# Opening of a four-layer graph kernel: order of the small loads, parts of x, place and lag of the ego products

**Trace summary.** One profiled execution on the slowest core, in us unless ns is written; L12 is line 12 of the kernel. 1 busy time (PEld: TensorE's weight loads), 2 busy tenths in 40 slices (PEclk: granted clock), 3 DMA queues, 4 the chain that ended last, 5 costly groups with the idle time before them and its releaser, 6 DMA issues.

```text
span 1487.7 us, 17934 instructions
## 1 busy us (share of the span) xinstructions
PE 1463.4 (98%) x7901; PEld 628.6 (42%) x7901; DVE 377.6 (25%) x383; ACT 257.2 (17%) x510; POOL 84.2 (6%) x67
## 2 busy tenths in 40 slices
PE   6999999999999999999999999999999999999998
PEld 4555555555555664333333333333333333333332
DVE  6583443454354334110110200000000011101121
ACT  3334343343433452000000000000000000000000
POOL 2210000000000018100000000000000000000000
PEclk9999999999999999999999999999999999999999
DMA  9999999999999998999996787989797848996997
GB/s 331 380 415 394 383 395 384 392 379 396 389 383 367 354 409 319 421 420 420 420 420 217 302 336 294 360 323 317 287 320 275 303 161 336 345 385 228 353 421 305
DMA packets 101777, 522.18 MB, mean 351 GB/s; under 512 B 19228, under 2 KB 19268, under 8 KB 55108
## 3 DMA queue, kind: packets, MB, share of 16 engines
q1 hardware_dynamic: 94612, 519.36, 90.1%
q10 hardware_dynamic: 7088, 1.67, 0.5%
HBM read 414.83 MB, written 106.17 MB: 350 GB/s over the span
## 4 chain that ended last, share of the span: by engine, by line
PE 95%; DMA 4%; DVE 1%; ACT 0%; issue 0%; ACTq 0%; POOL 0%; POOLq 0%; DVEq 0%
PE turned L527 34%; PE acc L527 33%; PE turned L553 12%; PE t_acc L538 12%; DMA staged<-adj_t 3%; PE t_acc L667 1%; PE turned L693 1%; DMA w_in<-in_L_gnn_W_i_dram 0%; PE t_rows L677 0%; PE turned L699 0%; PE acc L579 0%; PE t_acc L601 0%; PE t_rows L601 0%; PE t_rows L592 0%; ACTq L749 0%
## 5 line engine op out<-in xcount | busy, mean ns | idle before, releaser
L741 ACT ACTIVATE staged<-turned 128x512 f32<-128x512 f32 x360 | 183.7, 615 | 251.9 <-PE turned L553 251.4
L875 DVE TENSOR_REDUCE deg_part<-raw 128x4 f32<-128x3072 f32 (+1 forms) x70 | 220.4, 3192 | 0.0
L553 PEld LDWEIGHTS turned<-ident,raw 128*128 128x128 f32 x1600 | 173.6, 140 | 43.3 <-issue 43.3
L553 PE MATMUL turned<-ident,raw 128*128 128x128 f32 x1600 | 191.2, 275 | 0.0
L538 PE MATMUL t_acc<-raw,E 128*64 128x384 f32 (+1 forms) x1120 | 184.4, 474 | 0.0
L527 PE MATMUL acc<-staged,t_cur 128*64 128x512 f32 x720 | 167.7, 601 | 0.1
L527 PE MATMUL turned<-over_last,C 128*64 128x512 f32 x664 | 150.4, 593 | 0.0
L527 PE MATMUL turned<-over_last,R 128*64 128x512 f32 x616 | 139.9, 594 | 0.4 <-DMA over_last<-adj_t 0.4
L538 PEld LDWEIGHTS t_acc<-raw,E 128*64 128x64 f32 x1120 | 79.9, 138 | 103.9 <-issue 98.5
L1049 POOL TENSOR_TENSOR rstd<-rstd,minus_half 128x8 f32<-128x8 f32 (+1 forms) x30 | 44.2, 1474 | 1295.0 <-DVE rstd L866 1295.0
L527 PE MATMUL acc<-over_last,C 128*64 128x512 f32 x416 | 93.9, 593 | 0.0
(11 more groups left out here) (133 smaller groups left out, 804.6 us busy)
## 6 DMA issues: line engine op xcount, KB each, us to landing
over_last<-adj_t SPq DMA_DIRECT2D x177, 1024.0 KB, 8.2
staged<-adj_t SPq DMA_DIRECT2D x93, 1024.0 KB, 9.6
raw<-in_adj_dram SPq DMA_DIRECT2D x60, 1536.0 KB, 15.6
adj_t<-staged SPq DMA_DIRECT2D x60, 1536.0 KB, 12.6
over_wide<-adj_t SPq DMA_DIRECT2D x24, 1024.0 KB, 8.9
raw<-in_adj_dram SPq DMA_DIRECT2D x10, 1024.0 KB, 11.8
adj_t<-over_last SPq DMA_DIRECT2D x8, 1024.0 KB, 8.5
adj_t<-C SPq DMA_DIRECT2D x2, 1024.0 KB, 15.0
```

What stands on the lines that cost most here:

```text
L553: last = nc.tensor.transpose(turned[q % TURN_BANKS][:, a * P:(a + 1) * P], raw_of(g, u // 2 * 2 + b)[:, sub, c * P:(c + 1) * P], ident[:, :])
L741: nc.scalar.activation(turned_into(g, u)[:, i * B:(i + 1) * B], turned[q % TURN_BANKS][:, :], ACT.Copy) \
L875: nc.vector.tensor_reduce(deg_part[:, of(m), g], raw_of(g, m), AX.X, ALU.add).then_inc(deg_summed, 1)
```

**Starting point.**

| what | value |
|---|---|
| median of 3 runs | 1488.74 us |
| profiled execution, own time | 1489.6 us |
| its span in the trace | 1487.7 us |
| TensorE busy (PE) | 1463.4 us, 98% |
| first part of x (2 blocks) in, first VectorE operation | 4.26 us |
| `diag` rows in, first TensorE operation | 6.1 us |
| first load of `adj` rows issued, by the sync queue | 2.76 us |
| from one turning unit's stores to the next, in steady state | 8.1 us |

**Task.**

```python
h = relu(layernorm(x))                                   # R0 in the kernel
# layer 0
u = par_u[0]*par_u[1] * (diag_u[:, None]*h[:2048] @ W_u) + h[:2048]
i = par_i[0]*par_i[1] * (diag_i[:, None]*h[2048:] @ W_i) + h[2048:]
e = concatenate([u, i])                                  # E in the kernel
x = x + layernorm(adj @ (adj.T @ e)) * gamma + beta + h
h = relu(layernorm(x)); x = x + adj @ h                  # layer 1
# layer 2: x + Chebyshev sum with L = adj (three products with adj)
# layer 3: x + relu(a_norm @ (h @ W + b)), a_norm = normalised adj + I
```

**Patch.** The small weights of the opening (`w_in`) are issued by ScalarE's queue after the first GpSimd operation, which now clears `w_in`; the four `par` numbers are loaded by the sync queue instead, with a semaphore of their own, and VectorE waits for them at step 3 and not ahead of the first S. x comes in parts of 1, 2, 3 and 4 blocks in place of 2, 3 and 5, the last behind two loads of `adj` rows in place of one. ScalarE squares block 0 before it copies `diag`. TensorE's step m turns block m, forms products for block m-2 and then multiplies block m itself; VectorE takes a result back at lag 3. ScalarE issues the late weights after one more wait (`made` 3).

```diff
--- before.py
+++ after.py
@@ -29,7 +29,7 @@
 TURN_EARLY = {3: (0, 6), 5: (1, 6), 8: (2, 2)}
 SUMS_WITHIN = {5: 0, 7: 1, 10: 2}
 SUMS_AHEAD = 4
-X_PARTS = [(0, 2), (2, 5), (5, 10)]
+X_PARTS = [(0, 1), (1, 3), (3, 6), (6, 10)]
 PASSES = 5
 STAGED = 3
 EARLY_SLOTS = 1
@@ -286,7 +286,8 @@
         raw_in = [sem(f"raw_in{s}") for s in range(NB)]
         whole_in = [sem(f"whole_in{s}") for s in range(SLOTS)]
         stored = [sem(f"stored{s}") for s in range(STAGED)]
-        early_in = sem("early_in")
+        par_in = sem("par_in")
+        w_loaded = sem("w_loaded")
         late_in = sem("late_in")
         weights_ready = sem("weights_ready")
         x_in = [sem(f"x_in{i}") for i in range(len(X_PARTS))]
@@ -450,12 +451,16 @@
                 sp.dma_start(raw[:, m], adj_v[:, m, :, 0:GW]).then_inc(raw_in[m], 16)
 
             load_x(0)
+            load_x(1)
             sp.dma_start(diag_rows[0:U // P, :], du_d.rearrange("(t p) -> t p", p=P)).then_inc(diag_in, 16)
             sp.dma_start(diag_rows[U // P:NT, :], di_d.rearrange("(t p) -> t p", p=P)).then_inc(diag_in, 16)
-            load_x(1)
+            load_x(2)
+            for i, src in ((0, pu_d), (2, pi_d)):
+                sp.dma_start(par[:, i:i + 2], src.partition_broadcast(P)).then_inc(par_in, 16)
             load_first(0)
-            load_x(2)
-            for m in range(1, NB):
+            load_first(1)
+            load_x(3)
+            for m in range(2, NB):
                 load_first(m)
 
             def store(g, u):
@@ -568,20 +573,19 @@
                         last = nc.tensor.transpose(ego_turning[m % 2][:, i * P:(i + 1) * P],
                                                    S[m % 2][:, 2 * i:2 * i + 2, :].rearrange("p a d -> p (a d)"), ident[:, :])
                     last.then_inc(ego_turned, 1)
-                if 1 <= m <= NB:
-                    r = m - 1
-                    if r == 0:
-                        pe.wait_ge(early_in, 16 * 6)
-                    pe.wait_ge(ego_copied, r + 1)
-                    if r >= 1:
-                        pe.wait_ge(e_ready, r)
-                    for i in range(2):
-                        last = nc.tensor.matmul(ego_product[:, 2 * i:2 * i + 2, :], ego_t[r % 2][:, i * P:(i + 1) * P],
-                                                w_in[:, 0 if r * B < U else 1, :], start=True, stop=True)
-                    last.then_inc(ego_mult, 1)
                 if m >= 2:
                     pe.wait_ge(e_ready, m - 1)
                     products_for_t(0, m - 2)
+                if m < NB:
+                    if m == 0:
+                        pe.wait_ge(w_loaded, 16 * 4)
+                    pe.wait_ge(ego_copied, m + 1)
+                    if m >= 1:
+                        pe.wait_ge(e_ready, m)
+                    for i in range(2):
+                        last = nc.tensor.matmul(ego_product[:, 2 * i:2 * i + 2, :], ego_t[m % 2][:, i * P:(i + 1) * P],
+                                                w_in[:, 0 if m * B < U else 1, :], start=True, stop=True)
+                    last.then_inc(ego_mult, 1)
                 if m in TURN_EARLY:
                     turn_unit(0, TURN_EARLY[m][0], range(TURN_EARLY[m][1]))
 
@@ -741,21 +745,21 @@
                     nc.scalar.activation(turned_into(g, u)[:, i * B:(i + 1) * B], turned[q % TURN_BANKS][:, :], ACT.Copy) \
                         .then_inc(chunk_copied, 1)
 
-            for i, src in ((0, pu_d), (2, pi_d)):
-                act.dma_start(par[:, i:i + 2], src.partition_broadcast(P)).then_inc(early_in, 16)
-            act.wait_ge(made, 2)
+            act.wait_ge(made, 1)
             for i, src in ((0, wu_d), (1, wi_d)):
                 for h in range(2):
-                    act.dma_start(w_in[h * D:(h + 1) * D, i, h * D:(h + 1) * D], src).then_inc(early_in, 16)
-            act.wait_ge(diag_turned, 1)
-            nc.scalar.activation(diag[:, :], t_rows[:, 0:NT], ACT.Copy).then_inc(diag_ready, 1)
+                    act.dma_start(w_in[h * D:(h + 1) * D, i, h * D:(h + 1) * D], src).then_inc(w_loaded, 16)
             for m in range(NB + 2):
                 if m < NB:
                     square(("start", m), R0[:, of(m), :], sq[m % 2][:, 0:SUB, :])
+                if m == 0:
+                    act.wait_ge(diag_turned, 1)
+                    nc.scalar.activation(diag[:, :], t_rows[:, 0:NT], ACT.Copy).then_inc(diag_ready, 1)
                 if m >= 2:
                     copy_ego(m - 2)
                 if m - 2 in TURN_EARLY:
                     copy_unit(0, TURN_EARLY[m - 2][0], range(TURN_EARLY[m - 2][1]))
+            act.wait_ge(made, 3)
             w0123_v = w2_d.rearrange("k i o -> i k o")
             for dst, src in ((w3[0:D, 0:D], w3_d), (w3[D:2 * D, D:2 * D], w3_d),
                              (w0123[0:D, :, :], w0123_v), (w0123[D:2 * D, :, :], w0123_v),
@@ -875,28 +879,29 @@
                 nc.vector.tensor_reduce(deg_part[:, of(m), g], raw_of(g, m), AX.X, ALU.add).then_inc(deg_summed, 1)
 
 
-            for i in range(NB + 4):
+            for i in range(NB + 3):
                 for j, (first, _) in enumerate(X_PARTS):
                     if i == first:
                         dve.wait_ge(x_in[j], 16)
                 if i < NB:
                     centre(("start", i), X[:, of(i), :], of(i), R0[:, of(i), :])
+                if i == 3:
+                    dve.wait_ge(par_in, 16 * 2)
+                    chain.step(nc.vector.tensor_tensor(par[:, 0:1], par[:, 0:1], par[:, 1:2], ALU.mult))
+                    chain.step(nc.vector.tensor_tensor(par[:, 2:3], par[:, 2:3], par[:, 3:4], ALU.mult))
                 if 0 <= i - 1 < NB:
                     variance(("start", i - 1), sq[(i - 1) % 2][:, 0:SUB, :], of(i - 1))
                 if 0 <= i - 2 < NB:
                     m = i - 2
                     chain.step(relu_norm(("start", m), R0[:, of(m), :], of(m), R0[:, of(m), :]))
                     if m == 0:
-                        dve.wait_ge(early_in, 16 * 6)
-                        chain.step(nc.vector.tensor_tensor(par[:, 0:1], par[:, 0:1], par[:, 1:2], ALU.mult))
-                        chain.step(nc.vector.tensor_tensor(par[:, 2:3], par[:, 2:3], par[:, 3:4], ALU.mult))
                         dve.wait_ge(diag_ready, 1)
                     if m >= 2:
                         dve.wait_ge(ego_turned, m - 1)
                     nc.vector.tensor_tensor(S[m % 2], R0[:, of(m), :], over_features(diag[:, of(m)], SUB),
                                             ALU.mult).then_inc(ego_ready, 1)
-                if 0 <= i - 4 < NB:
-                    m = i - 4
+                if 0 <= i - 3 < NB:
+                    m = i - 3
                     dve.wait_ge(ego_mult, m + 1)
                     stt(E[:, of(m), :], ego_product, par[:, 0:1] if m * B < U else par[:, 2:3], R0[:, of(m), :],
                         ALU.mult, ALU.add).then_inc(e_ready, 1)
@@ -1030,11 +1035,11 @@
         def _(pool):
             op = nc.gpsimd
             chain = Chain(pool, pool_step)
+            op.memset(w_in[:, :, :], 0.0).then_inc(made, 1)
             chain.step(op.memset(ident[:, :], 0.0))
             op.affine_select(out=ident[:, :], in_=ident[:, :], compare_op=ALU.not_equal, fill=1.0, base=0,
                              pattern=[[-1, P]], channel_multiplier=1).then_inc(made, 1)
             chain.step(op.memset(w3[:, :], 0.0))
-            op.memset(w_in[:, :, :], 0.0).then_inc(made, 1)
             chain.step(op.memset(minus_half[:, :], -0.5))
             chain.step(op.memset(centring[:, :], 0.0))
             chain.step(op.memset(centring[0:D, 0:D], -1.0 / D))
```

**Estimate beforehand.** TensorE was taken to bound the kernel from its first products at 17.47 us; 2.6 us earlier, less 1.0, plus 1.0 made 2.6 us, mostly lasting. Forecast 1486.1 us, between 1484.8 and 1487.8; a change within 0.2% had 0.60.

**Outcome.** New time over old: 0.9985, so close to no change.

Over 20 runs each, taken together, the kernel after has a median of 1487.01 us (1485.36 to 1489.19) and the kernel before 1488.97 us (1487.65 to 1491.33). The ratio is 0.9985, 95% interval 0.9978 to 0.9992: about 2.2 us shorter, with 1.2 to 3.3 us possible (the two medians lie 1.96 us apart). That is inside the forecast range, and a gain of less than 0.2%. The profiled execution took 1486.9 us, its span is 1485.0 us (1487.7 before).

What follows compares the result with a forecast made beforehand.

Steps and rivals of the forecast that it cites:

- TensorE bounds the kernel from its first products on: From the first products for adj.T @ e at 17.47 us TensorE hardly stops; its largest kind of transfer wait totals 1.5 us.
- The first scaled block begins 2.6 us earlier: VectorE's S of block 0 no longer waits for all six small loads: about 8.5 us instead of 11.09.
- From block 0 to block 2 it takes 1.0 us longer: VectorE's steps to S of block 2 grow from 4.2 to 5.2 us: `par` products 0.4, taking back block 0 0.5, perhaps waiting.
- The ego product moved behind the first products brings 1.0 us: TensorE's 0.99 us ego product leaves the stretch between turning block 2 and the first products; its needed copy is hidden.
- Most of the 2.6 us should last: `adj` loads are issued about 21 us ahead of use; the first, some 1.5 us later, may cost a few tenths.
- the way to a slower time: Late last part of x stalls VectorE at block 6, then TensorE: about 1490 us; slower by over 0.2% had 0.06.

**Why the prediction was right in the whole and where a step of it missed.**

The main cause of the gain, 2.2 us of 1489, is the loads and the waits and ScalarE's order that go with them. Before, VectorE held the scaled block 0 back until the last small weight had landed at 10.6 us, and began it at 11.09 us; after, it begins at 7.70 us. With the loads, parts and waits of the change but the old order and lag the kernel took 1486.57 us against 1489.43 (ratio 0.9984, interval 0.9975 to 0.9993), and with the new order and lag alone 1490.63 (1.0009, interval 0.9999 to 1.0018). The other half of the change, the small `ego` product placed behind the large products and results taken back one step earlier (lag 3), brought nothing that can be measured, or cost something.

Point by point, each step of the forecast in short and then what the runs showed:

- TensorE bounds the kernel from its first products on, so what is taken off their start is the gain. Right about the bound: between the first group and 575 us the two traces run alike to 0.02 us. It took for granted that work behind the start keeps its length, and that failed, below.
- The first scaled block begins 2.6 us earlier, at 8.5 us, when its layer norm and `diag` (landed at 6.5 us) are ready. It was 3.4 us. `diag` landed at 5.2 us, though it stood behind one more part of x, and was copied by 5.8 us; what the block waited for was the layer norm, which ended at 7.67 us and not at 9.35 as before. The forecast had taken nothing into account for ScalarE: its square of block 0 began at 4.92 us in place of 6.54. Before, it stood behind the copy of `diag` (6.44 us); after, it stood directly behind ScalarE's table load, which came at 3.63 in place of 4.54 us, with two issues fewer ahead of it in ScalarE's queue. x of block 0 was centred by then (at 3.81 us), so in this trace the smaller first part of x, in at 2.94 in place of 4.26 us, can have given only a few tenths of it: an estimate, since with x at 4.26 us the block would have been centred at about 5.1 us.
- From block 0 to block 2 it takes 1.0 us longer, with the `par` products, the result of block 0 and a small wait. It was 1.3 us longer (5.55 against 4.22), and the wait was for `par`, not for the product: 0.47 us in this trace, 0.6 to 2.2 us in the four others with the same loads. That load of 1 KB, moved to the queue that also issues x and the `adj` rows, landed 4.7 to 6.5 us after its issue at 4.65 us. Before, it had landed 4.2 us after its issue at 1.21 us from ScalarE's queue. The Trainium skill (Trainium Kernel Development and Optimization, "Key Constraints") says that transfers issued from the SP, ACT and POOL queues run on the same 16 DMA engines; these landings fit that and don't test it, since the issue moved to a later time along with the queue.
- The ego product moved behind the first products brings 1.0 us. The distance from block 2's scaling to the products fell by 1.0 us, as forecast, and the start came 3.05 us earlier where 2.6 was forecast. But most of this term is no gain.
- Most of the 2.6 us should last, less a few tenths for later loads of `adj` rows. This is the step that failed. The first such load was issued 2.4 us later and not 1.5 (5.13 against 2.76 us), and yet TensorE waited for none of them in the opening. The start was 3.05 us earlier, and of these 1.22 were left at the first group: 1.12 went because the first 16 products took 4.98 us and not 3.86, and 0.71 because each ego product that follows large products takes 0.64 us and not 0.45, partly made good by shorter turnings, and because TensorE waits 0.17 us at 47.87 us for a scaled block that stands behind VectorE's 3.35 us sum of `adj` rows. The new order alone had the same 0.71 us.
- The forecast of the way to a slower time, the last part of x late behind two loads of `adj` rows: it didn't occur. No wait of TensorE on that path is in the trace; with the old order and the new loads VectorE waited 0.2 us for that part, at 19.87 us.

Why the 16 products took longer: a matmul of 384 columns took 0.31 us on the mean in 4.98 us, 1.2 columns per ns, and 0.17 us in the next 16, 2.25 per ns. These are TensorE's two levels, 1.2 and 2.4 GHz. Ahead of them it had been idle most of the time (from 0 to 10 us it was busy for 1.55 us). With 48 idle turnings ahead of them (128x128 turnings of the identity that nothing reads) they took 2.80 us, the order and the loads being the same. The Trainium skill (TensorE: Matmul & The Clock Gate, "What's actually happening") says that the clock is throttled by default and that activity releases it, 1.2 GHz cold and 2.4 GHz warm; the durations agree. What is done in the slow stretch is paid double. Moving the small product out of it only moved more of the large products into it. In the old order the 16 took 3.53, 3.83 and 3.93 us in the timelines of three traces, in the new one 3.88, 5.02, 5.05 and 5.27 where no dense turnings stood ahead.

That the sum came out near the measured gain is partly chance: a start earlier than forecast, and a loss not forecast. And the traces account for a part of the gain only: at the first group the two traces of the kernel after are 1.22 and 0.65 us ahead of the one of before, and behind it nothing of the change is seen, while the 20 runs each differ by 2.2 us (1.2 to 3.3). Part of the rest may be that the one profiled execution of before began well: in it the last small weight landed at 10.60 us, in two other traces with the old loads at 10.91 and 11.70, so that the scaled block 0 began at 11.09, 11.39 and 12.19 us; with the new loads it began between 7.70 and 7.82 us in all five traces. How often it lands late isn't shown. The trace alone would have misled as well: its spans differ by 2.7 us, of which 1.2 lie between the first group and 613 us, in waits for transfers at 580 to 610 us that only the profiled execution of before had.

Open: how much of the gain is due to the small weights, to the smaller first part of x and to ScalarE's squaring ahead of the copy of `diag`, which were not run apart. What the traces say is above: half of the 3.4 us is the wait for the small weights with the `par` products, half the earlier layer norm. With the small weights alone the block would have waited for its layer norm, and with the layer norm alone for the weights; that is read from one pair of traces and not from runs. Whether the loads alone are better than the whole change isn't shown either: 1486.57 and 1486.52 to 1487.01 us, intervals that overlap; only one trace each, 58.12 against 59.22 and 59.79 us at the first group, points that way.

**What to carry to other kernels.**

An engine that waits for one semaphore shared by several loads waits for the last of them: give each use the load it needs, and see in the rows when that one lands. When the bounding engine starts earlier, look at what it will then run into: here its own slow clock, a small load that landed 4.7 to 6.5 us after its issue and the landing of its next operands took most of an earlier start. Compare several traces stretch by stretch before a difference is put down to a change; a span can carry a microsecond that another execution of the same kernel doesn't have.

**What the hardware showed that was not expected.**

- TensorE at half speed was still there after idle work: 13 turnings of the identity between 3.3 and 7.5 us, and 4 more up to 13.1 us, left it slow at 8.2 us and through all 16 products to 20.1 us. With 29 turnings between 1.75 and 7.2 us it was fast from 5.4 us on, and with 19 more up to 14.8 us it stayed so over gaps up to 1.8 us. The kernel before with 32 idle turnings up to 11.1 us and 9 more had full speed at 12.7 to 16.9 us and lost it by 17.4 us, after gaps of 1.5, 0.8 and 1.1 us.
- The column of the granted clock doesn't show this. Kernel after, by stretches (us, PE busy and operations, PEclk, DMA share, GB/s):

```profile
14.00:19.00 5.00, 5.00 (x18) 1.00 1.21 319
19.00:24.00 5.00, 5.00 (x35) 1.00 0.97 379
```

It reads 1.00 in both, while twice as many operations pass in the second; here only the durations tell the level.
- A load of 1 KB landed 4.7 to 6.5 us after its issue at 4.65 us, when transfers of x and `adj` rows were under way (that they are the cause isn't shown); the four loads of the small weights (16 KB each), issued between 1.1 and 3.0 us, landed in 2.1 to 3.1 us in the five traces with the new loads, and in 3.9 to 7.8 us in the three where they were issued between 2.0 and 3.9 us.
